# A four-layer graph network in one kernel: one-hots of more stages compare with PSUM, and group sums share fewer PSUM banks under fewer semaphore steps

### What does this kernel compute?

```python
# x = _layernorm(x + layer(x)) for each of the four
# layer 1 (e0): attention of 4 heads, 64 features
messages = h_fwd[src] * direction[:, 0:1] + h_rev[src] * direction[:, 1:2]
exp_scores = jnp.exp(scores - scores.max(axis=0, keepdims=True))
sum_exp = jax.ops.segment_sum(exp_scores, dst, num_segments=N)
...
# layer 2 (e1): top 32 of the projected features, mean over incoming edges
msg = _maxk(feat @ W_neigh, 32)[src]
summed = jax.ops.segment_sum(msg, dst, num_segments=n)
deg = jax.ops.segment_sum(jnp.ones(...), dst, num_segments=n)
...
# layer 3 (e2f, e2b): 16 relations, forward and backward over the edges
proj = jnp.einsum('ni,rio->rno', feat, W)
m = (proj[etypes, src_idx] + bias) * norm_per_edge[:, None]
segment_sum(m, dst_idx, num_segments=n)
...
# layer 4 (e3a, e3b): two graph-transformer layers, 8 heads, 128 features
att = jnp.clip(jnp.einsum('ehd,ehd->eh', q, k), -10.0, 10.0)
res = (expAtt / (attNorm + 1e-08))[..., None] * v
agg = jax.ops.segment_sum(res, rows, num_segments=n)
```

### What does the change do?

The stages e2b, e3a and e3b compare with column numbers that lie in PSUM bank 6 or 7, where e2b had them in bank 4 and the attentions in SBUF. The sums of e1 and e2f put two tiles in a bank, two groups through four banks. Those of the attentions use three banks, half a group in each; those of e2b six, two for a half. Semaphores count groups, or halves, where they counted tiles; `drain` takes the place of VectorE's waits on its own semaphores between adds. In e1, e2f and e2b one-hots are made two groups ahead. The degree of a node is summed in e0 and no more in e1. The accumulator is cleared by VectorE ahead of e0, and the sorted codes are loaded ahead of the backward weights.

```diff
+        here_back = ps[:, 6, 0:P]
+        here_att = ps[:, 7, 0:P]
+        here = {"e1": here_sum, "e2f": iota[:, :], "e2b": here_back, "e3a": here_att, "e3b": here_att}
...
+        SUMS, ADDS = dict.fromkeys(turn, 1) | dict.fromkeys(["e2b", "e3a", "e3b"], 2), dict.fromkeys(turn, 1) | dict.fromkeys(["e2b", "e3a", "e3b"], 2)
...
+        def sum_of(s, n, k, width):
+
+            if s in ("e0", AGAIN):
+                return ps[:, G * (n % 2) + k, 0:width]
+            if s == "e2b":
+                return ps[:, (2 * n + k // 2) % 3 * 2 + k % 2, 0:width]
+            at = k % 2 * 256
+            if s in ATTENTIONS:
+                return ps[:, 4 + (2 * n + k // 2) % 3, at:at + width]
+            return ps[:, n % 2 * 2 + k // 2, at:at + width]
+
+        def adder(dve, s, block, n, width, before=None):
...
             def add(k):
                 b = of_tile[k]
-                if not whole or k == 0:
-                    after(dve, of(s, "tile_sum"), tiles0[s] + n * G + (G if whole else k + 1))
-                after(dve, of(s, "tile_added"), tiles0[s] + n * G + k)
...
+                if k % sums == 0:
+                    after(dve, of(s, "group_sum"), sums0[s] + SUMS[s] * n + k // sums + 1)
+                if before is None:
+                    dve.drain()
+                else:
+                    before(k)
...
-        def sum_tile(pe, s, n, h, k, bank, banks, width, rhs):
-
-            after(pe, of(s, "tile_added"), tiles0[s] + n * G + k - banks + 1)
-            nc.tensor.matmul(ps[:, bank + k, 0:width], onehot[:, h, k, :], rhs,
-                             start=True, stop=True).then_inc(sem(of(s, "tile_sum")), 1)
+        def sum_group(pe, s, n, h, width, rhs):
+
+            sums, adds = G // SUMS[s], G // ADDS[s]
+            for k in range(G):
+                if k % adds == 0:
+                    if s == "e2b" or s in ATTENTIONS:
+                        after(pe, "group_added", adds0[s] + max(2 * n + k // 2 - 2, 0))
+                    else:
+                        after(pe, of(s, "group_added"), adds0[s] + max(n - 1, 0))
+                last = nc.tensor.matmul(sum_of(s, n, k, width), onehot[:, h, k, :], rhs(k), start=True, stop=True)
+                if k % sums == sums - 1:
+                    last.then_inc(sem(of(s, "group_sum")), 1)
...
+        AHEAD = 2
...
         def sum_dve(dve, s, slots, words, block, width, loop=groups):
+            for n in range(AHEAD):
+                next_one_hot(dve, s, slots, words, n)
+
             def body(n, h):
-                later = not isinstance(n, int) or n > 0
-                if later:
-                    add = adder(dve, s, block, n - 1, 0, width)
-                    add(0)
-                after(dve, "tile_sum", tiles0[s] + G * (n - R + 1))
-                one_hot(dve, s, slots, words, n, h)
-                if later:
-                    for k in range(1, G):
-                        add(k)
+                next_one_hot(dve, s, slots, words, n + AHEAD)
+                add_group(dve, s, block, n, width)
             loop(dve, body)
-            add_tiles(dve, s, block, NG - 1, 0, width)
...
-            with dve.Fori(0, BINS) as b:
+            for b in range(BINS):
                 count_bin(dve, b)
...
-            pool.wait_ge(sem("gd_done"), 1)
-            pool.memset(acc[:, :], 0.0).then_inc(sem("acc_clear"), 1)
...
+            link(nc.vector.memset(acc[:, :], 0.0))
+            dve.wait_ge(sem("table_stored"), TABLE_STORED["d0"])
+            link(nc.vector.memset(msgA[:, :, :, W0:W0D], 1.0))
...
                 dve.wait_ge(sem("pf_ev"), NB * PAIRS)
+                link(nc.vector.memset(acc[:, :], 0.0))
```

More of the change, by code:

```diff
@@ L230, in gnn_program @@
         groups0 = {s: NG * n for s, n in turn.items()}
-        tiles0 = {s: T * n for s, n in turn.items()}
+        SUMS, ADDS = dict.fromkeys(turn, 1) | dict.fromkeys(["e2b", "e3a", "e3b"], 2), dict.fromkeys(turn, 1) | dict.fromkeys(["e2b", "e3a", "e3b"], 2)
+        sums0 = {s: sum(NG * SUMS[x] for x in STAGES[:n]) for s, n in turn.items()}
+        adds0 = {s: sum(NG * ADDS[x] for x in STAGES[:n]) for s, n in turn.items()}
+        onehots0 = {s: NG * (n - 1) for s, n in turn.items() if n > 0}
         def of(s, name):
@@ L254, in rows_summed @@
         def rows_summed(pool, s):
-            return lambda n, h: after(pool, "tile_sum", tiles0[s] + G * (n - R + 1) if n >= R else 0)
+            return lambda n, h: after(pool, "group_sum", summed(s, n - R) if n >= R else 0)
         def rows_scored(pool, s):
@@ L278, in tile_blocks, with summed @@
             return numbers
-        def adder(dve, s, block, n, bank, width, whole=False):
+        def summed(s, n):
+            return sums0[s] + SUMS[s] * (n + 1)
+        def sum_of(s, n, k, width):
[7 more added lines that the diff above has]
+            return ps[:, n % 2 * 2 + k // 2, at:at + width]
@@ L291, in adder @@
-            return add
-        def add_tiles(dve, s, block, n, bank, width):
-            add = adder(dve, s, block, n, bank, width)
+                if k % sums == 0:
[4 more added lines that the diff above has]
+                    before(k)
+                added = nc.vector.tensor_tensor(acc[:, bass.ds(b * width, width)], acc[:, bass.ds(b * width, width)],
+                                                sum_of(s, n, k, width), ALU.add)
@@ L295, in add_tiles, with add_group @@
+                if k % adds == adds - 1:
+                    added.then_inc(sem(of(s, "group_added")), 1)
+                return added
+            return add
+        def add_group(dve, s, block, n, width):
+            add = adder(dve, s, block, n, width)
             for k in range(G):
                 add(k)
-        def sum_tile(pe, s, n, h, k, bank, banks, width, rhs):
-            after(pe, of(s, "tile_added"), tiles0[s] + n * G + k - banks + 1)
-            nc.tensor.matmul(ps[:, bank + k, 0:width], onehot[:, h, k, :], rhs,
-                             start=True, stop=True).then_inc(sem(of(s, "tile_sum")), 1)
+        def sum_group(pe, s, n, h, width, rhs):
+            sums, adds = G // SUMS[s], G // ADDS[s]
+            for k in range(G):
[7 more added lines that the diff above has]
+                    last.then_inc(sem(of(s, "group_sum")), 1)
@@ L305, in sum_pe @@
         def sum_pe(pe, s, width, loop=groups):
             def body(n, h):
-                after(pe, "tile_onehot", groups0[s] + n + 1)
+                after(pe, "tile_onehot", onehots0[s] + n + 1)
                 after(pe, f"rows_ready{h}", gathered(s, n, h))
-                for k in range(G):
-                    sum_tile(pe, s, n, h, k, 0, G, width, rows[:, h * G + k, 0:width])
+                sum_group(pe, s, n, h, width, lambda k: rows[:, h * G + k, 0:width])
             loop(pe, body)
+        AHEAD = 2
@@ L313, in sum_dve, with next_one_hot @@
+        def next_one_hot(dve, s, slots, words, n):
+            if n < NG:
+                after(dve, "group_sum", summed(s, n - R) if n >= R else 0)
+                one_hot(dve, s, slots, words, n, n % R)
         def sum_dve(dve, s, slots, words, block, width, loop=groups):
+            for n in range(AHEAD):
+                next_one_hot(dve, s, slots, words, n)
             def body(n, h):
-                later = not isinstance(n, int) or n > 0
-                if later:
-                    add = adder(dve, s, block, n - 1, 0, width)
-                    add(0)
@@ L427, in count_bin @@
         def count_bin(dve, b):
[L429 to L432, removed]
+            kbf, *_ = scratch_gd
+            mask = scratch_gd[1 + b % 2]
+            after(dve, "gd_count", b - 1)
+            nc.vector.tensor_scalar(mask, kbf, iota[:, b:b + 1], 0.0, ALU.is_equal, ALU.add,
+                                    accum_out=cnt[:, b:b + 1]).then_inc(sem("gd_count"), 1)
         def rank_bin(dve, b, steps):
@@ L495, in sort_pe @@
             for half in range(2):
-                ge = tile_ge[0:NB - 1, half * (T // 2):(half + 1) * (T // 2)]
-                nc.tensor.matmul(ps[:, 4 + half, 0:T // 2], ones[0:NB - 1, :], ge, start=True, stop=True)
-                last = nc.tensor.matmul(ps[0:1, 6 + half, 0:T // 2], tend[0:NB - 1, 2:3], ge, start=True, stop=True)
+                last = nc.tensor.matmul(ps[0:1, 6 + half, 0:T // 2], tend[0:NB - 1, 2:3],
+                                        tile_ge[0:NB - 1, half * (T // 2):(half + 1) * (T // 2)], start=True, stop=True)
+            last.then_inc(sem("sort_blocks"), 1)
+            for half in range(2):
+                last = nc.tensor.matmul(ps[:, 4 + half, 0:T // 2], ones[0:NB - 1, :],
+                                        tile_ge[0:NB - 1, half * (T // 2):(half + 1) * (T // 2)], start=True, stop=True)
             last.then_inc(sem("sort_blocks"), 1)
@@ L513, in pack_codes, with top_of, less_top @@
             link(nc.vector.tensor_tensor(left[:, 0:EC].bitcast(i32), part_i, et_i, ALU.bitwise_or))
[L514 to L526, removed]
+        def top_of(dve, r):
```

(87 more changed lines are left out.)

87 lines of the change are left out of this document (36 added, 51 removed).

### What did one profiled run look like?

One profiled execution on the slowest core, in us unless ns is written; L12 is line 12 of the kernel. 1 busy time (PEld: TensorE's weight loads), 2 busy tenths in 40 slices (PEclk: granted clock), 3 DMA queues, 4 the chain that ended last, 5 costly groups with the idle time before them and its releaser, 6 DMA issues.

```text
span 8873.3 us, 80105 instructions
## 1 busy us (share of the span) xinstructions
PE 5061.6 (57%) x17709; PEld 3393.5 (38%) x17709; DVE 4532.7 (51%) x11317; ACT 1227.7 (14%) x4097; POOL 5229.6 (59%) x5325
## 2 busy tenths in 40 slices
PE   3444444555653178777776655556555555555556
PEld 2333332222232033444444333335545554554444
DVE  5656568666652024444444333335555555555555
ACT  3555552000000000000000000002111112111112
POOL 4666662666667721666666666664666664666564
PEclk7766777777666589788887766667677677777677
DMA  3222222333322035444444333332222222222222
GB/s 86 47 48 46 48 48 47 91 89 90 91 83 43 17 106 166 126 135 133 134 132 105 89 91 89 91 87 77 81 82 82 82 83 75 82 81 81 79 83 70
DMA packets 499431, 753.21 MB, mean 85 GB/s; under 512 B 217890, under 2 KB 351256, under 8 KB 498712
## 3 DMA queue, kind: packets, MB, share of 16 engines
q0 software_dynamic: 236352, 604.00, 24.6%
q1 hardware_dynamic: 262616, 144.15, 5.6%
HBM read 622.95 MB, written 124.79 MB: 84 GB/s over the span
## 4 chain that ended last, share of the span: by engine, by line
PE 30%; another core or an unknown queue 27%; issue 19%; DVE 12%; SPq 5%; POOL 3%; DMA 2%; DVEq 2%; ACT 2%; POOLq 0%; ACTq 0%
PE ps L301 18%; DVE acc L289 5%; SPq L1502 5%; PE ps L2069 4%; PE ps L996 3%; POOL rows L249 3%; PE ps L1389 2%; PE ps L1380 2%; DVE onehot L270 1%; DMA rows<-table2b,slots_s 1%; DVEq L275 1%; DVEq L289 1%; DVE top L520 1%; ACT msg L687 1%
## 5 line engine op out<-in xcount | busy, mean ns | idle before, releaser
L289 DVE TENSOR_TENSOR acc<-acc,ps 128x257 f32 (+3 forms) x4992 | 1880.0, 377 | 2674.3 <-remote 1427.5
L301 PE MATMUL ps<-rows,onehot 128*128 128x257 f32 (+1 forms) x4992 | 1851.8, 506 | 1425.7 <-issue 714.6
L249 POOL DMA_INDIRECT rows<-table,slots_d x1664 | 1638.3, 985 | 1010.8 <-issue 526.3
L301 PEld LDWEIGHTS ps<-rows,onehot 128*128 128x128 f32 x4992 | 1068.2, 239 | 2264.8 <-issue 1310.6
L301 PE MATMUL ps<-msg,onehot 128*128 128x136 f32 (+1 forms) x4992 | 1262.0, 414 | 725.2 <-remote 392.3
L301 PEld LDWEIGHTS ps<-msg,onehot 128*128 128x128 f32 x4992 | 1002.4, 259 | 963.6 <-issue 818.3
L249 POOL DMA_INDIRECT rows<-table2f,slots_d x832 | 803.7, 966 | 759.8 <-DMA table2f<-big 326.5
L249 POOL DMA_INDIRECT rows<-table3b,slots_s x832 | 828.1, 995 | 536.4 <-DVE msg L1442 281.6
L249 POOL DMA_INDIRECT rows<-table3a,slots_s x832 | 825.2, 992 | 532.4 <-DVE msg L1442 279.5
L249 POOL DMA_INDIRECT rows<-table2b,slots_s x832 | 798.3, 959 | 441.4 <-issue 227.4
L1389 PE MATMUL ps<-big,msg 128*128 x3328 | 636.3, 352 | 628.7 <-issue 402.7
(11 more groups left out here) (308 smaller groups left out, 4489.3 us busy)
## 6 DMA issues: line engine op xcount, KB each, us to landing
table2f<-big SPq DMA_DIRECT2D x80, 640.0 KB
table2b<-msg SPq DMA_DIRECT2D x200, 256.0 KB
rows<-table,slots_d POOLq DMA_INDIRECT x1664
slots_d<-recs_d SPq DMA_DIRECT2D x832, 2.5 KB
rows<-table2f,slots_d POOLq DMA_INDIRECT x832
rows<-table2b,slots_s POOLq DMA_INDIRECT x832
rows<-table3a,slots_s POOLq DMA_INDIRECT x832
rows<-table3b,slots_s POOLq DMA_INDIRECT x832
```

The costliest lines, as they stand in the source:

```text
L249: nc.gpsimd.indirect_dma_start(out=rows[:, j, 0:width], out_offset=None, in_=table[:, :], in_offset=bass.IndirectOffsetOnAxis(ap=slots[:, ...
L289: nc.vector.tensor_tensor(acc[:, bass.ds(b * width, width)], acc[:, bass.ds(b * width, width)], ps[:, bank + k, 0:width], ALU.add).then_in ...
L301: nc.tensor.matmul(ps[:, bank + k, 0:width], onehot[:, h, k, :], rhs, start=True, stop=True).then_inc(sem(of(s, "tile_sum")), 1)
```

### What were the times without the change?

| what | value |
|---|---|
| time, median of 3 runs | 8,887.85 us (8,836.75 to 8,907.91) |
| profiled execution, its own time | 8,875.09 us |
| its span in the trace | 8,873.3 us |
| GpSimd (gather issue) busy | 5,229.6 us, 59% |
| TensorE matmul busy | 5,061.6 us, 57% |
| VectorE busy | 4,532.7 us, 51% |
| ScalarE busy | 1,227.7 us, 14% |

### What was predicted before the run?

The prediction bounded the decoupling gain by 185 us of gather pauses in the backward sums. It summed 90 + 90 + 60 + 20 + 10 + 20 + 40 = 330 us, a little less for noise, giving 8,570 us (8,380 to 8,790 us).

### Faster or slower?

Run time went up by 1.0%.

The kernel became slower by 1%: 8,966.77 us median (8,949.54 to 8,976.0, 10 runs) against 8,877.04 us (8,836.75 to 8,907.91, 10 runs) for the kernel before on the same chip. The ratio is 1.0102, with a 95% interval of 1.0085 to 1.0119. The forecast was 8,570 us, with a range of 8,380 to 8,790 us.

The account below looks back on a forecast made before the run.

Parts of the forecast that it names:

- e1: Edge stage of layer two, 1,220 us before: looser coupling of TensorE and VectorE gains 90 us.
- "that order stays": Attentions: gathers wait 279.5 us for VectorE's weighting of the values, not for sums; little gain, 20 us counted for each.
- Pauses in the summing stages: Layer two and backward sums: 185 us of pauses bound the gain from looser TensorE-VectorE coupling; 90 us counted for each.
- Forward sums (e2f), 60 us: Layer three's forward sums: the same decoupling gains 60 us, as the projections still interleave there.
- Codes loaded earlier and clearing moved: Before the forward sums: loading sorted codes ahead of the backward weights and clearing the accumulator earlier give about 20 us.
- The start, 10 us: Start of the kernel: unrolled counts and VectorE's clearing give 10 us.
- Layer one, 20 us: Layer one's edge stage: a gain put at 20 us, no mechanism given.
- A one-hot costs nearly the same from PSUM and SBUF: Attentions: a one-hot costs 692 ns from SBUF against 684 ns from PSUM, so little is gained.
- The feared way: Drains before 3,300 adds hold VectorE 0.1 us longer, group waits delay adds; about 9,000 us; slower by over 1%: 0.05.
- the other side: The slower outcome: decoupling only pays for drains and whole-group waits, about 9,000 us; chance 0.05 for over 1% slower.

### Why was the prediction wrong?

The main cause of the measured outcome is the grain of one semaphore in the attentions. The change lets TensorE signal the sums of two tiles together, because they now share a PSUM bank; before, VectorE's first add of a group waited for one tile. In the attentions TensorE's sums start when VectorE has weighted the values, and VectorE's add comes one operation of 0.69 us later, so the second tile's sum lies open on VectorE's path. This was shown on the changed kernel with a bank for each tile and one-hots from SBUF in the attentions: when only the signals of the sums went from two tiles back to one, the time went from 8,907.5 to 8,799.8 us. That is 107.7 us, or 0.26 us for each of 416 groups, a little less than one tile's sum: the four tiles of a group took 1.19 us at the higher granted clock (1.0) and 2.08 us at the lower (0.5), which is 0.30 and 0.52 us for one. VectorE's path sets when rows are weighted, and that frees the gathers' ring, so both attentions stretched: 1,340.0 to 1,392.4 us and 1,346.4 to 1,403.9 us.

Step by step:

- **Attentions, "that order stays", a gain of 20 us each: wrong, and it decided the sign.** The order of the operations did stay; what one of its waits asks for did not. The forecast took coarser signals for a saving everywhere, and gave no reason for the 20 us. No run shows a saving by them; in the attentions the consumer came early, and the two stages lost 110 us instead of gaining 40.
- **Pauses in the summing stages belong to the handover between TensorE and VectorE, half of 185 us gained in e2b and as much in e1: wrong.** The gathers of the backward sums (e2b) took 1,220.3 us before and 1,218.7 us after; the one-hots of layer two (e1) spanned 1,220.3 us before and 1,217.2 us after. With half of the adds left out e2b took 1,198.9 us, with a quarter of the columns summed 1,209.7 us, against 1,204.1 to 1,214.4 us for the same stage with neither on a chip of about the same speed. The waits that the profile puts down to adds and sums were real, but they were links behind another event: TensorE's completions arrived 8 and 14 us after its matmuls while GpSimd issued indirect transfers, the later one when the ring was full and GpSimd had stopped. In the stretch before the forward sums, taking away 314 such transfers brought about as many matmuls of the projections from 400 us down to 70 us, and the last sum's wait from 34 us to 0.2 us; VectorE's own semaphores came late there too, by up to 5.09 us. That the pauses of e2b have the same cause is inferred from their shape (30 of 52 come twenty gathers apart) and from what didn't move them; no run took GpSimd's transfers away inside e2b.
- **Forward sums (e2f), 60 us: mis-sized, and half of what came is not the handover's.** The gathers took 20.3 us less. But about 10 us of that fell before the 17th gather, where the kernel before stood still with a full ring until its first one-hot was made:

```profile
3533.41 0.95 POOL L249 DMA_INDIRECT rows<-table2f,slots_d  x1 [11.91 <-PE ps L301]
```

- **Codes loaded earlier and clearing moved, 20 us ahead of the forward sums: half came, and not there.** From the last gather of layer two to the first of the forward sums it took 742.2 us before and 746.8 us after, so nothing was gained ahead of that stage. The first one-hot came 25.2 us earlier (3528.1 to 3502.9), of which 12 us or so were carried along from the start, and that spared the 10 us at the start of the gathers.
- **The start, 10 us: right in kind**, 14.1 us. Layer one, 20 us, brought nothing that shows.
- **A one-hot costs nearly the same from PSUM and SBUF: right.** The median in the attentions was 692 ns from SBUF and 684 ns from PSUM, 3 us over 416 one-hots, and with SBUF put back alone in the attentions the kernel stayed at 1.012 of the kernel before.
- **The feared way, drains slower by 0.1 us than the semaphores, was not it.** No row stood behind that 0.1 us. VectorE's gap between two adds of a group in e2b is 0.17 us with drains and was 0.21 us with semaphores. The forecast's price for the other side, 9,000 us, was near the outcome, but by another mechanism.

The Trainium skill, page "TensorE: Matmul & The Clock Gate", section "The cost: per-tile semaphore tail", says of small matmuls packed into the array that signalling once on the last tile is sound and saves about 26 ns for each increment left out. If that held for these matmuls too, the attentions' 832 fewer increments would be worth some 22 us, an estimate; measured, signals for two tiles cost 107.7 us more than signals for one, and the measurement decides where a consumer is waiting.

With the attentions put back as they were the rest of the change is worth 0.12% (ratio 0.9988, 0.9975 to 1.0002), which is hardly distinguishable from nothing.

### What carries over to other kernels?

Before signals are made coarser, ask at each wait who arrives first: if the consumer is already waiting and sits on the path that sets the pace, an extra tile in a signal can cost nearly that tile's time in each round (0.26 us here). When a wait for an engine is longer than that engine's records explain, compare the end of its last operation with the start of whoever waits for it, before the wait is put down to work or to the handover. A time is compared with one from the same chip, stage by stage too: here a stage of unchanged code (e2b) took 1,204.1 to 1,218.7 us over five runs on two chips. Indirect transfers of GpSimd beside short chains of dependent work are worth moving apart where nothing forces them together.

### What did the runs show of the hardware?

- The adds that wait for TensorE's semaphores came 8 and 14 us after the recorded end of its matmuls in e2b, where GpSimd issued a gather each 1.25 us until its ring was full, and 34 us after it beside its 314 indirect stores. VectorE waited 5.09 us for its own semaphore there, and not at all without the stores. With GpSimd silent, 161 matmul records and their evictions fitted into 70 us; with its transfers beside them 146 took 400 us, with TensorE's recorded busy time only 74.24 us of that.
- The Trainium skill, page "DMA: Bandwidth & Descriptors", section "SWDGE vs HWDGE vs iDMA", says that GpSimd writes the descriptors of its transfers into rings in SBUF. Whether that traffic is what holds back the completions no run here shows.
- Reading a one-hot's column numbers from PSUM or SBUF made next to no difference: 684 ns from PSUM, 682 and 692 ns from SBUF. With a quarter of the columns and a granted clock of 0.51 instead of 0.67, e2b's gathers still took 1,209.7 us.
